# Copies and normalisations moved from VectorE to ScalarE in the first stage of a two-layer block, and a new schedule for its later phases

### Which function is being tuned?

```python
x = _layernorm(x + _L0_attn_ref(x, ...))   # 16 heads of 16, causal, own layer norm with gamma and beta
x = _layernorm(x + _L0_ffn_ref(x, ...))    # x @ (ternary weight * scale).T
x = _layernorm(x + _L1_attn_ref(x, ...))   # 16 heads, 4 key/value heads, unit q and k, rope, window of 128
x = _layernorm(x + _L1_ffn_ref(x, ...))    # 8 heads with 8 experts each, top 2, for values and outputs

# in _L1_ffn_ref
gate_v = _get_sel_gate(x, sel_v_w, rs)     # sigmoid, top 2 of 8, normalised
gate_o = _get_sel_gate(x, sel_o_w, rs)
v = jnp.einsum('bshep,bshe->bhsp', xv, gate_v)
att = jax.nn.softmax(jnp.einsum('bhqp,bhkp->bhqk', q, k) * SCALE, axis=-1)
ctx = jnp.einsum('bhqk,bhkp->bqhp', att, v)
out = jnp.einsum('bshep,hepd->bsd', ctx[:, :, :, None, :] * gate_o[..., None], o_w)
```

### What was edited?

Thirteen copies of a batch from PSUM (one half of q1, the four oT1, the second halves of the three tTm and the two tTe) go from VectorE to ScalarE, and so do the normalisations x1, x2 and x3, now one activation with scale rstd and bias -mean*rstd; GpSimd's root makes that bias in two more steps. The places of the later phases get new numbers, and the order of the stages within a place changes on SyncE, GpSimd and ScalarE. VectorE and TensorE keep their order.

```diff
-        FIRST_AT = (-39, -36)
+        FIRST_AT = (-38, -36)
-        WEIGH_AT, WEIGHED_AT = 30, 35
-        BACK_AT = (88, 90, 92, 94)
-        TURNS_AT = ((97, 99), (122, 124), (140, 142))
-        OUT_AT, OUT_READ_AT = (102, 103, 106, 107), (104, 104, 108, 108)
-        FFN_AT, FFN_READ_AT = (127, 128, 131, 132), (129, 129, 133, 133)
-        QKV_AT = (144, 146, 148, 150)
-        NORMS_AT = 153
-        WIN_AT, WIN_STEP = 158, 16
-        LATE_AT = ((233, 235), (250, 252))
-        PROJ_AT, PROJ_READ_AT = (238, 239, 241, 242), (240, 240, 243, 243)
-        LOGIT_AT = 262
-        GATES_AT, GATES_STEP = 268, 2
-        LAST_AT = 310
+        WEIGH_AT, WEIGHED_AT = 31, 35
+        BACK_AT = (85, 87, 89, 91)
+        TURNS_AT = ((94, 95), (118, 121), (136, 138))
+        OUT_AT, OUT_READ_AT = (96, 97, 100, 100), (98, 98, 100, 101)
+        FFN_AT, FFN_READ_AT = (124, 124, 127, 128), (125, 125, 128, 129)
+        QKV_AT = (140, 142, 144, 146)
+        NORMS_AT = 149
+        WIN_AT, WIN_STEP = 154, 16
+        LO1_AT, T1_AT, S1_AT, AV1_AT, OT1_AT, ON1_AT = 2, (4, 6, 8), 10, (16, 20), 22, 25
+        LATE_AT = ((229, 231), (246, 248))
+        PROJ_AT, PROJ_READ_AT = (235, 235, 237, 238), (236, 236, 239, 239)
+        VAR_AT, ROOT_AT = (104, 110, 130), (108, 112, 129)
+        CENTRE_AT, ADDED_AT = 105, 107
+        VAR4_AT, ROOT4_AT = 240, 242
+        X1_AT, X2_AT, X3_AT = 114, 135, 245
+        LOGIT_AT, HI_AT = 260, 254
+        GATES_AT, GATES_STEP = 264, 2
+        LAST_AT = 329
...
-            places(sp, shifts_in, heads_in, residual_in, results_out)
+            places(sp, shifts_in, residual_in, results_out, heads_in)
...
-            def root(ready, count, steps, mv_, ve_, rstd_, done):
+            def root(ready, count, steps, mv_, ve_, nmean_, rstd_, shift_, done):
                 pool.wait_ge(ready, count)
                 g_.tensor_tensor(out=ve_[:], in0=mv_[:, :, 1], in1=eps[:], op=ALU.add).then_inc(root_step, 1)
-                pool.wait_ge(root_step, steps)
-                g_.tensor_tensor(out=rstd_[:], in0=ve_[:], in1=mhalf[:], op=ALU.pow).then_inc(done, 1)
+                g_.tensor_tensor(out=nmean_[:], in0=zero[:], in1=mv_[:, :, 0], op=ALU.subtract).then_inc(root_step, 1)
+                pool.wait_ge(root_step, 3 * steps - 1)
+                g_.tensor_tensor(out=rstd_[:], in0=ve_[:], in1=mhalf[:], op=ALU.pow).then_inc(root_step, 1)
+                pool.wait_ge(root_step, 3 * steps)
+                g_.tensor_tensor(out=shift_[:], in0=nmean_[:], in1=rstd_[:], op=ALU.mult).then_inc(done, 1)
...
-            places(pool, middle, late, causal, window)
+            places(pool, window, late, middle, causal)
...
                 for n, at in enumerate(TURNS_AT):
-                    if r == at[0] + 1:
-                        act.wait_ge(tr_ps, 6 * b + 2 * n + 1)
-                        a.activation(tTm[:, 0, :], ps[:, MIDB, :], ACT.Copy).then_inc(tr_sb, 1)
+                    for k in range(DK):
+                        if r == at[k] + 1:
+                            act.wait_ge(tr_ps, 6 * b + 2 * n + k + 1)
+                            a.activation(tTm[:, k, :], ps[:, MIDB, :], ACT.Copy).then_inc(tr_sb, 1)
+                for t in range(NT):
+                    if r == X1_AT + t // 2:
+                        act.wait_ge(rstd_ready, 3 * b + 2)
+                        a.activation(x1[:, t, :], z[:, t, :], ACT.Identity, bias=shift[:, t:t + 1],
+                                     scale=rstd[:, t:t + 1]).then_inc(x1_ready, 1)
...
+                    for n, at in enumerate(T1_AT):
+                        if c == at + 1:
+                            act.wait_ge(t1_ps, 3 * (NT * b + t) + n + 1)
+                            if n == 0 and NT * b + t:
+                                act.wait_ge(s1_ps, STEPS1 * b + FIRST1[t])
+                            to = k1[:, t % 2] if n == 2 else q1[:, n * HG:(n + 1) * HG, :]
+                            a.activation(to, ps[:, SCB, :].rearrange("p (j q) -> p j q", q=P), ACT.Copy).then_inc(t1_a, 1)
+                    if c == OT1_AT:
+                        act.wait_ge(av1_ps, 7 * b + 2 * t + 1)
...
+                        a.activation(oT1[:], ps[:, WVB, :], ACT.Copy).then_inc(ot1_ready, 1)
...
-            places(act, attention, window, project, middle, late)
+            places(act, attention, window, late, middle, project)
...
-                    if c == 7:
-                        dve.wait_ge(t1_ps, 3 * count + 2)
-                        if count:
-                            dve.wait_ge(s1_ps, STEPS1 * b + FIRST1[t])
-                        v.tensor_copy(q1[:, HG:, :], ps[:, SCB, :].rearrange("p (j q) -> p j q", q=P)).then_inc(t1_d, 1)
-                    if c == 22:
...
-                        v.tensor_copy(oT1[:], ps[:, WVB, :]).then_inc(ot1_ready, 1)
```

More of the change, by code:

```diff
@@ L113, in first_layers @@
         rstd = sb("rstd", [P, NT])
+        nmean = sb("nmean", [P, NT])
+        shift = sb("shift", [P, NT])
+        nmean4 = sb("nmean4", [P, NT])
+        shift4 = sb("shift4", [P, NT])
+        zero = sb("zero", [P, NT])
         qkv = sb("qkv", [P, NT, QKV])
@@ L203, in first_layers @@
         t1_a = sem("t1_a")
-        t1_d = sem("t1_d")
         s1_ps = sem("s1_ps")
@@ L338, in results_out @@
                     sp.dma_start(dram["x3"][b], x3[:].rearrange("p t d -> p (t d)")).then_inc(x3_stored, 16)
-                if r == LATE_AT[1][1] + 4:
+                if r == HI_AT + 2:
                     sp.wait_ge(xhi_ready, b + 1)
@@ L430, in _ @@
             g_.memset(tri, 0.0).then_inc(const_p, 1)
-            pool.wait_ge(const_p, 3)
+            g_.memset(zero[:], 0.0).then_inc(const_p, 1)
+            pool.wait_ge(const_p, 4)
             g_.affine_select(out=tri[:, P:2 * P], in_=tri[:, P:2 * P], compare_op=ALU.is_ge, fill=MASKED, base=0,
@@ L464, in middle @@
                                      op=ALU.add).then_inc(beta_ready, 1)
-                for n, at in enumerate((OUT_READ_AT[3] + 2, OUT_READ_AT[3] + 9, FFN_READ_AT[3] + 2)):
+                for n, at in enumerate(ROOT_AT):
                     if r == at:
                         roots[0] += 1
-                        root(var_ready, 3 * b + n + 1, roots[0], mv, ve, rstd, rstd_ready)
+                        root(var_ready, 3 * b + n + 1, roots[0], mv, ve, nmean, rstd, shift, rstd_ready)
             def window(b, r):
                 for t in range(NT):
-                    k = r - WIN_AT - WIN_STEP * t - 12
+                    k = r - WIN_AT - WIN_STEP * t - S1_AT - 2
                     if 0 <= k < (2 * KV if t else KV):
@@ L484, in late @@
             def late(b, r):
-                if r == PROJ_READ_AT[3] + 2:
+                if r == ROOT4_AT:
                     roots[0] += 1
-                    root(var4_ready, b + 1, roots[0], mv4, ve4, rstd4, rstd4_ready)
+                    root(var4_ready, b + 1, roots[0], mv4, ve4, nmean4, rstd4, shift4, rstd4_ready)
                 for part in POOL_PARTS:
@@ L546, in middle @@
                 for n, at in enumerate(TURNS_AT):
-                    if r == at[0] + 1:
-                        act.wait_ge(tr_ps, 6 * b + 2 * n + 1)
-                        a.activation(tTm[:, 0, :], ps[:, MIDB, :], ACT.Copy).then_inc(tr_sb, 1)
+                    for k in range(DK):
[7 more added lines that the diff above has]
+                                     scale=rstd[:, t:t + 1]).then_inc(x1_ready, 1)
+                    if r == X2_AT + t // 2:
+                        act.wait_ge(rstd_ready, 3 * b + 3)
+                        if b >= 2:
+                            act.wait_ge(z4_ready, NT * (b - 2) + t + 1)
+                        a.activation(x2[b % 2][:, t, :], z[:, t, :], ACT.Identity, bias=shift[:, t:t + 1],
+                                     scale=rstd[:, t:t + 1]).then_inc(x2_ready, 1)
                 for t, at in enumerate(QKV_AT):
@@ L587, in window @@
                         a.activation(v1aug[:, t, :, 0:HD], qkv[:, t, QK:QKV].rearrange("p (g d) -> p g d", g=KV), ACT.Copy).then_inc(v1_ready, 1)
-                    if c == 5:
-                        act.wait_ge(t1_ps, 3 * (NT * b + t) + 1)
-                        if NT * b + t:
[L591 to L596, removed]
+                    for n, at in enumerate(T1_AT):
[7 more added lines that the diff above has]
+                        act.wait_ge(av1_ps, 7 * b + 2 * t + 1)
+                        if NT * b + t:
+                            act.wait_ge(on1_ps, NT * b + t)
+                        a.activation(oT1[:], ps[:, WVB, :], ACT.Copy).then_inc(ot1_ready, 1)
+                    k = c - S1_AT - 1
                     if 0 <= k < (2 * KV if t else KV):
@@ L605, in late @@
                 for n, at in enumerate(LATE_AT):
[L606 to L609, removed]
+                    for k in range(DK):
+                        if r == at[k] + 1:
+                            act.wait_ge(tre_ps, 4 * b + 2 * n + k + 1)
```

(44 more changed lines are left out.)

### What did one profiled run look like?

The page is one execution under the profiler, slowest core; times in us unless marked ns, Lnnn a source line. Parts: engine busy times, 40 slices in busy tenths (PEclk is TensorE's granted clock), DMA queues, the critical chain, the costliest instruction groups (busy, mean ns, idle before and its releaser), DMA issues. The chain is left out here.

```text
span 3340.4 us, 58408 instructions
## 1 busy us (share of the span) xinstructions
PE 3030.7 (91%) x15506; PEld 2346.8 (70%) x15506; DVE 2579.8 (77%) x6756; ACT 1489.5 (45%) x3606; POOL 1478.4 (44%) x2063
## 2 busy tenths in 40 slices
PE   5889888888876649999999999999999999999996
PEld 3555555555543338888888888888888888888884
DVE  4566677776865358888888888888888888888886
ACT  2445454454554224444444444444444444444444
POOL 0213233333333225545555555555555454555546
PEclk8999999999997669999999999999999999999998
DMA  3222112122100040111111010111101011011102
GB/s 98 86 65 70 48 61 85 41 69 81 31 26 23 26 180 26 38 54 38 38 54 38 25 66 25 38 46 45 38 25 66 26 37 66 25 38 54 38 30 70
DMA packets 61577, 169.67 MB, mean 51 GB/s; under 512 B 12432, under 2 KB 26128, under 8 KB 50704
## 3 DMA queue, kind: packets, MB, share of 16 engines
q1 hardware_dynamic: 61456, 168.28, 14.5%
HBM read 132.06 MB, written 35.65 MB: 50 GB/s over the span
## 5 line engine op out<-in xcount | busy, mean ns | idle before, releaser
L1551 PE MATMUL psB<-whl,cT 128*128 128x512 f32 x3120 | 777.1, 397 | 1.9 <-DVE cT L1498 0.9
L1551 PE MATMUL psB<-whl,xhlB 128*128 128x512 f32 x3072 | 745.6, 391 | 2.1 <-DVE part L1429 2.1
L1551 PEld LDWEIGHTS psB<-whl,cT 128*128 128x128 f32 x3120 | 579.0, 188 | 141.2 <-DVE vacc L1433 6.2
L1551 PEld LDWEIGHTS psB<-whl,xhlB 128*128 128x128 f32 x3072 | 577.1, 188 | 130.5 <-DVE part L1429 3.4
L1361 ACT ACTIVATE weighted<-psB,go 128x256 f32<-128x256 f32 x1040 | 431.2, 470 | 376.8 <-PE psB L1551 370.3
L1315 POOL TENSOR_TENSOR total<-weighted 128x256 f32<-128x256 f32 x260 | 192.3, 739 | 857.5 <-ACT weighted L1361 824.1
L1433 DVE SCALAR_TENSOR_TENSOR vacc<-psB,gs,vacc 128x128 f32<-128x128 f32 x1536 | 435.5, 342 | 41.9 <-PE psB L1551 41.1
L688 DVE TENSOR_REDUCE nmx<-psA 128x1 f32<-128x128 f32 (+3 forms) x512 | 246.0, 485 | 277.2 <-PE psA L957 274.5
L1315 POOL TENSOR_TENSOR total<-total,weighted 128x256 f32<-128x256 f32 x520 | 400.9, 771 | 69.1 <-ACT weighted L1361 37.5
L449 POOL TENSOR_SCALAR_AFFINE_SELECT pT<-pT 128x256 f32<-128x256 f32 x256 | 108.4, 424 | 455.5 <-ACT pT L535 454.8
L535 ACT ACTIVATE pT<-psA 128x384 f32<-128x384 f32 (+1 forms) x384 | 199.3, 525 | 205.4 <-PE psA L980 164.1
(11 more groups left out here) (188 smaller groups left out, 5050.9 us busy)
## 6 DMA issues: line engine op xcount, KB each, us to landing
xhlB<-routed_input SPq DMA_DIRECT2D x65, 1024.0 KB, 4.8
stage<-in_wf SPq DMA_DIRECT2D x8, 2304.0 KB, 9.4
split_heads<-raw SPq DMA_DIRECT2D x32, 512.0 KB, 2.8
q<-split_heads SPq DMA_DIRECT2D x192, 64.0 KB, 2.2
k<-split_heads SPq DMA_DIRECT2D x192, 64.0 KB, 2.3
routed_input<-xhl SPq DMA_DIRECT2D x8, 1024.0 KB, 3.9
x_in<-in_x SPq DMA_DIRECT2D x8, 512.0 KB, 4.1
x<-in_x SPq DMA_DIRECT2D x8, 512.0 KB, 4.5
```

Of the source, the lines that this page charges most:

```text
L1551: last = mm(out, stationary(s), moving(m), start=(k == 0), stop=(k == n - 1))
```

### What were the times without the change?

| | |
|---|---|
| time, median of 3 | 3347.59 us (3343.68 to 3350.34) |
| profiled execution | 3342.15 us |
| its span | 3340.4 us |
| busy over the span: PE (matmul) | 3030.7 us, 91% |
| DVE (VectorE) | 2579.8 us, 77% |
| ACT (ScalarE) | 1489.5 us, 45% |
| POOL (GpSimd) | 1478.4 us, 44% |
| granted TensorE clock, mean | 0.956 |

### Faster or slower?

The kernel now needs 1.5% less time.

The changed kernel takes 3297.91 us (3293.17 to 3298.45, 3 runs) against 3347.59 us: ratio 0.9854, 95% interval 0.984 to 0.9867, 49.7 us less. The profiled execution has a span of 3296.2 us.

What follows compares the result with a forecast made beforehand. TensorE sets the first stage's pace, with about 15% waiting. 22 us fewer VectorE waits less 4 us on ScalarE leaves 18 us in 3.9 batches, 37 us for eight: 3310 us, from 3270 to 3346 us.

Steps and rivals of the forecast that it cites:

- half of the 43.6 us of three waits for VectorE: First stage, 300 to 800 us: TensorE's waits for turned-query copy, maxima and low half of projections would shrink by 22 us.
- ScalarE gives back about 4 us: First stage, 300 to 800 us: the work moved to ScalarE would cost about 4 us of the 22 us gained.
- 37 us for eight: First stage: 18 us net in 3.9 batches, 4.6 us a batch, makes 37 us saved over eight batches.
- The row that carried my sum: 300 to 800 us: TensorE waits 19.7 us for the turned queries' copy, expected to shrink as it no longer queues behind maxima.
- twelve normalisations of 256 columns: Each batch in the first stage: moving them takes perhaps 4 us off VectorE, at about the same price on ScalarE.
- The way to a slower end that I had named: ScalarE stands still at normalisations until GpSimd's longer root ends, delaying exponentials: 64 us less 37 us, about 3375 us; slower 0.15.
- I counted no gain there: Drain of the last batches: steps begin about four places earlier, but each root has two more GpSimd steps; no gain.

### Why was the prediction right in its time and wrong in its reason?

**Outcome.** I forecast 3310 us, from 3270 to 3346, faster with 0.75. Measured: 3297.91 us, ratio 0.9854 (0.984 to 0.9867). The side and the range held; the mechanism that the sum rested on did not, and that the number came close is luck.

**The main cause.** The gain comes from the new places, for which my sum had no term, and they do not give it without the window and late phases at theirs. With the new places and stage orders alone, every copy and normalisation left on its old engine, the kernel took 3287.96 us, ratio 0.9831 (0.9814 to 0.9847), against 0.9854 (0.984 to 0.9867) for the full change: on top of the places the work moved to ScalarE takes nothing more off. With the window and late phases then put back to their old places it took 3345.78 us, ratio 1.0. With only the stage orders put back it took 3287.81 us. TensorE's waits for VectorE between the first and the last maximum (the steady stretch) tell the same: 93.6 us before, 45.7 us with the places alone, 93.7 us with the old window and late places.

**The step that failed.** I said that half of the 43.6 us of three waits for VectorE goes because thirteen copies and twelve normalisations a batch leave it, and that ScalarE gives back about 4 us: 18 us in 3.9 batches, 37 us for eight. Scaled in the same way the two terms are 45 us and 8 us. With the moves alone, at the old places, TensorE's waits for VectorE did fall by nearly that, 41.6 us to 52.0 us, but its waits for ScalarE rose by 29.7 us to 52.3 us: the "4 us" was the term that was mis-sized. That stretch became 20.2 us shorter (884.7 to 864.5 us), of which 7.9 us is TensorE's own busy time, and the whole kernel only 13 us (3331.84 us, ratio 0.9971, 0.9959 to 0.9982). ScalarE was busy 342.69 of 700 us, but an average of slack does not say whether it is free in the place where the copy falls due. The second failure is the larger one: the new places, put at nothing in this stretch, shorten it by 60.5 us when they come alone (884.7 to 824.2 us).

**What I took for VectorE's load was a queue at certain places.** The row that carried my sum, 19.7 us of waiting for the copy of the turned queries from 300 to 800 us, which I put down to the maxima ahead of the copy, is where the reading went wrong. This is one of its 16 waits, in the timeline of the kernel before (start us, duration us, engine, line, operation; in brackets the idle time before it and what ended it):

```profile
495.48 0.56 DVE L688 TENSOR_REDUCE nmx<-psA 128x1 f32<-128x384 f32 x1 [0.55 <-PE psA L957]
...
495.95 0.68 DVE L845 COPY oT<-psA 128x512 f32<-128x512 f32 x1
...
496.55 0.68 DVE L724 COPY tTm<-psA 128x512 f32<-128x512 f32 x1
...
497.14 1.46 DVE L368 TENSOR_TENSOR gw<-gw,m 128x512 f32<-128x512 f32 x1
498.53 0.54 DVE L688 TENSOR_REDUCE nmx<-psA 128x1 f32<-128x384 f32 x1
...
499.00 0.67 DVE L840 CAST q<-psA 128x512 fp32r<-128x512 f32 x1
...
499.82 0.63 PE L912 MATMUL psA<-ident,split 128*128 128x128 f32 x4 [2.42 <-DVE q L840]
```

The copy itself takes 0.67 us. TensorE waits 2.42 us because between two maxima VectorE works off three steps that belong to different phases of different batches: the windowed output (oT), a turn of the middle phase (tTm) and a step of the gates (gw), from 495.95 to 498.53, 2.6 us. Their places say why they meet: in turns of 64, the windowed output of one batch, the turn of a second and the gates of a third all fall on place 36, and this copy on place 37. At the new places the same copy, still on VectorE, stands directly behind one narrow maximum. The timeline of the kernel with the places alone:

```profile
404.24 0.28 DVE L698 TENSOR_REDUCE nmx<-psA 128x1 f32<-128x128 f32 x1
404.43 0.68 DVE L850 CAST q<-psA 128x512 fp32r<-128x512 f32 x1
...
405.84 0.66 PE L922 MATMUL psA<-ident,split 128*128 128x128 f32 x4
```

The next turn begins 0.73 us after the copy ended, without a wait for it; over the whole stretch this wait went from 26.3 us to nothing with no work moved, and it came back, 24.6 us, when the window and late phases alone were put back. For the other waits that shrank, what stood ahead was not followed in this way.

**The parts that made up the 49.7 us.** The places gave 57 us (1.0 to 0.9831 of 3345). On top of them the thirteen copies gave 20 us: with the copies on ScalarE and the normalisations left on VectorE the kernel took 3267.66 us, the shortest time of all. The normalisations and the longer root then cost 28 us (ratio 0.9854 against 0.9771). 57 + 20 - 28 = 49. So the copies were worth about half of the 37 us that I had hoped for from all moves, and the rest of the moves cost as much again or more. All moves together gained 13 us at the old places and nothing at the new ones. The copies without the normalisations were not tried at the old places.

**The normalisations.** I priced twelve normalisations of 256 columns at half a copy, 340 ns, and "about the same" on ScalarE. In the kernel before they take 571 to 603 ns on VectorE, 7.0 us a batch instead of 4, and on ScalarE 584 to 593 ns, as long as a 512-column copy there (592 ns): the size was wrong, the "about the same" right. But at the new places VectorE needs only 405 to 486 ns for them, so there the move takes less off VectorE than it puts on ScalarE. The way to a slower end that I had named, that ScalarE stands still until the root is done, was half right. In the steady stretch it does not wait for the root, but it is longer at work, and TensorE's wait for the windowed exponential behind it is 24.3 us where it is 15.8 us with the copies alone on ScalarE. In the drain, from the last maximum to the last store of the gates, it stands once, for the x3 of the last batch (total us, times, longest):

```profile
ACT x L642 <- POOL shift L469: 12.3, 1, 12.3
```

Most of that is time in which there was nothing to normalise yet; the root itself took 1.7 us, and TensorE then waited 5.9 us for this x3, where it waited 4.8 us with the normalisations on VectorE.

**The drain.** I counted no gain there, and in sum there is none: 269.4 us before, 272.1 us after. But two parts cancel: with the places alone it takes 271.8 us, with the copies on ScalarE as well 264.0 us, and the normalisations with their longer root take the 8.1 us back.

**The clock.** Part of the gain of the steady stretch is not waiting. Of the 60.5 us that the places alone take off it, TensorE's waits for VectorE are 47.9 us, and TensorE's busy time falls by 14.9 us, from 754.7 to 739.8 us, for 4442 and 4455 recorded matmuls, as the granted clock there rises from 0.95 to 0.97. By the Trainium skill, "TensorE: Matmul & The Clock Gate", Part 1, the gate knows two levels only, 1.2 and 2.4 GHz; the mean granted clocks here are then mixtures of the two. The trace agrees as far as it goes: the changed kernel has a stretch at 1.00 (500 to 600 us, TensorE busy 91.92 us) and one at 0.53 in the drain (1100 to 1150 us, busy 19.32 of 50 us).

**Occupancy.** VectorE's busy time in the steady stretch fell by 69.6 us with the moves alone (601.4 to 531.8 us), for 13 us of the kernel's time, and by 14.4 us with the places alone (587.0 us), for 57 us. The Trainium skill, "Perfetto Trace Analysis", section "Identifying the Most-Contended Engine", says to optimise the engine with the highest occupancy first, and to judge TensorE by its FLOPs and its weight loads instead of its matmuls. By its weight loads, 504.3 of 884.7 us, TensorE stands behind VectorE's 601.4 us, and relief of VectorE's load is what gave the smaller gain here. Under "Optimization Strategy" the same page says to find the gaps on the engine and what blocks them. On TensorE's gaps, and followed on to what stood ahead of the blocking copy in VectorE's queue, this led to the three steps in the timeline above.

**What stays open.** Which meetings make up the 57 us is not settled. The place of the window among the eight maxima of a pair is not enough for it: with the window four places later on the kernel before, and eight later at the new places, both at the new place modulo 8, the kernels took 3356.18 and 3368.97 us, with as much waiting for VectorE as before (93.2 and 99.9 us). Nor is it the one large pile of about 5 us of VectorE's work that moving the gates alone by four places makes: 3299.42 us, and 8.1 of the 11 us added are in the drain. Moving two steps that meet VectorE on one PSUM bank gave 10 us. What remains is the window's and the late phase's steps as a whole; that it is many small meetings is likely, since each shift brought waits at other steps, but it was not shown. The window's share and the late phase's were not tried apart, nor their new places with all others left as before, so it is shown that the gain needs them and not that they would bring it alone. The normalisations were not tried without the longer root.

### What carries over to other kernels?

Where batches are laid over one another in program order, a wait for an engine well below full load (VectorE was busy 68% of this stretch) can be a question of what stands just ahead in its queue: look at the timeline before the wait, count whose steps those are, and try another offset before moving work. A move to an emptier engine can hand the wait over, as it did here for 29.7 of 41.6 us, if that engine is not free in that place. When a change bundles moves and a new schedule, run each alone: here one part of it cost 28 us and hid behind the rest.

### What did the runs show that I had not expected?

- A ScalarE activation of 256 columns from SBUF with scale and bias took 584 to 593 ns, and a copy of 512 columns out of PSUM 592 ns: of these two kinds, the one with half the columns was no shorter.
- VectorE's own normalisation grew shorter when the places changed: means of 571 to 603 ns before, 405 to 486 ns with the places and the copies moved, the same 256 columns (300 to 800 us). It goes with GpSimd: in these two traces the normalisations during which GpSimd executed nothing took 397 to 407 ns, and those that overlapped one of its instructions took 399 to 860 ns; 38 of 44 overlapped before, 30 of 52 after. No run changed GpSimd's work alone to test it.
- Four places more or less for the window and late phases moved the time by 57 us, more than any move of work in this study; the three shifts of the window that were tried, two at the new places and one on the kernel before, all ended at the time of the kernel before or above it.
